# Router products from raw transposes, and the third pass routed earlier, in a macaron block with a top-1 mixture of experts

## What was changed

- The router products are made from transposes of the raw rows x. Once, at the start, TensorE makes the column mean of the router weights and VectorE subtracts it from them; since (x − mean)·rstd·Wr = rstd·(x·(Wr − column mean)), VectorE multiplies the product by rstd and then adds br, one instruction more in each pass. The transposes wait for x and no longer for the normalised rows, which are made behind them (new entries `rows` in ORDER) for the experts alone. This holds in all four passes.
- In the first and the last pass the deviation is computed once for all 16 columns instead of for eight and eight.
- In the last pass ScalarE makes normalised rows 0 to 7 and all high halves, GpSimd rows 8 to 15; VectorE made rows 8 to 15 and two of the four high halves before.
- VectorE's order: in the first pass the low halves of the rows are spread over the ranking and the low parts of W1 come behind the index, with `split_b2` ahead of them. In the third pass choice, ranking and index stand ahead of the coefficient slices from step 64 on, with a scan half-step beside every second of their instructions; the low halves are spread over the ranking; 14 pairs are copied among the steps of the second scan and one is copied during the last pass's ranking, where it was 9 among the steps.
- TensorE's order: pairs 0 and 1 of the third pass go ahead of the slot gates, pairs 0 to 14 ahead of the last pass's norm, against 0 to 12 with the norm between 12 and 14; 6 scatters instead of 9 stand ahead of the last gathers on GpSimd.

```diff
@@ -62,18 +62,19 @@
-DVE_ROWS = {(0, 1), (1, 0), (1, 1), (3, 1), (PASSES, 0), (PASSES, 1)}
-LOGITS_AT = 14
-HIGH_BY_DVE = {1: G4, PASSES - 1: G4 // 2}
-LAST_BEFORE = 9
+DVE_ROWS = {(0, 1), (1, 0), (1, 1), (PASSES, 0), (PASSES, 1)}
+POOL_ROWS = {(PASSES - 1, 1)}
+WHOLE = {0, PASSES - 1}
+LOGITS_AT = 15
+LAST_BEFORE = 6
...
     ("norm", 0, 0), ("norm", 0, 1), ("norm", 0, 2), ("norm", 0, 3),
-    ("logits", 0), ("gate", 0), ("rank", 0), ("inverse", 0),
+    ("logits", 0), ("rows", 0, 0, G4), ("gate", 0), ("rank", 0), ("inverse", 0),
     ("tiles", 0, 0, 1), ("slot_gates", 0), ("tiles", 0, 1, 11), ("norm", 1, 0), ("tiles", 0, 11, 12), ("norm", 1, 1), ("tiles", 0, 12, 13),
@@ -83,16 +84,18 @@
     ("norm", 2, 0), ("norm", 2, 1), ("norm", 2, 2), ("norm", 2, 3),
-    ("logits", 2), ("proj", 1, 1), ("gate", 2), ("outputs", 1, 0), ("rank", 2), ("inverse", 2), ("slot_gates", 2), ("outputs", 1, 1),
-    ("tiles", 2, 0, 5), ("outputs", 1, 2), ("tiles", 2, 5, 10), ("outputs", 1, 3), ("outputs", 1, 4), ("post", 1),
-    ("tiles", 2, 10, 13), ("norm", 3, 0), ("norm", 3, 1), ("tiles", 2, 13, LOGITS_AT), ("norm", 3, 2), ("norm", 3, 3),
-    ("logits", 3), ("tiles", 2, LOGITS_AT, 15), ("rank", 3), ("tiles", 2, 15, 18), ("inverse", 3),
-    ("tiles", 2, 18, NS), ("gate", 3), ("tiles", 3, 0, 1), ("slot_gates", 3), ("tiles", 3, 1, NS),
+    ("logits", 2), ("rows", 2, 0, G4), ("proj", 1, 1), ("gate", 2), ("outputs", 1, 0), ("rank", 2), ("inverse", 2),
+    ("tiles", 2, 0, 2), ("slot_gates", 2), ("tiles", 2, 2, 3), ("outputs", 1, 1), ("tiles", 2, 3, 8),
+    ("outputs", 1, 2), ("tiles", 2, 8, LOGITS_AT), ("outputs", 1, 3), ("outputs", 1, 4), ("post", 1),
+    ("norm", 3, 0), ("norm", 3, 1), ("norm", 3, 2), ("norm", 3, 3), ("logits", 3), ("rows", 3, 0, 2),
+    ("tiles", 2, LOGITS_AT, LOGITS_AT + 1), ("tiles", 2, LOGITS_AT + 1, 17), ("rows", 3, 2, G4), ("rank", 3),
+    ("tiles", 2, 17, 20), ("inverse", 3),
+    ("tiles", 2, 20, NS), ("gate", 3), ("tiles", 3, 0, 1), ("slot_gates", 3), ("tiles", 3, 1, NS),
 ]
-LOGITS_IN = {0: 0, 2: NS % 2, PASSES - 1: LOGITS_AT % 2}
+LOGITS_IN = {0: 0, 2: NS % 2, PASSES - 1: (LOGITS_AT + 1) % 2}
...
@@ -361,9 +368,10 @@
-            load_x(0)
-            sp.dma_start(wr[:], wr_in).then_inc(small_loaded, 16)
-            sp.dma_start(br[:, 0, :], br_in.broadcast_to([P, E])).then_inc(small_loaded, 16)
+            load_x(0, range(2))
+            sp.dma_start(wr[:], wr_in).then_inc(wr_loaded, 16)
+            load_x(0, range(2, G4))
+            sp.dma_start(br[:, 0, :], br_in.broadcast_to([P, E])).then_inc(br_loaded, 16)
             sp.dma_start(w1_raw, w1_in).then_inc(w1_loaded, 16)
...
@@ -462,6 +471,15 @@
+            def last_rows():
+                pool.wait_ge(scale_ready[PASSES - 1], 1)
+                for n in range(8, NB):
+                    ins = pool.tensor_scalar(xn[1][:, n, :], x[1][:, n, :], mv[:, n, 0:1], rstd[:, n:n + 1],
+                                             ALU.subtract, ALU.mult)
+                    if n % 4 == 3:
+                        ins.then_inc(last_rows_by_pool, 1)
@@ -474,6 +492,7 @@
             scatters(2, 0, LAST_BEFORE)
+            last_rows()
             gathers(3)
@@ -490,27 +509,39 @@
-            def four_columns(use, h, k):
+            def centre_weights():
+                pe.wait_ge(wr_loaded, 16)
+                pe.matmul(y_ps[0][:, 0:E], mean_of, wr[:], start=True, stop=True).then_inc(wr_centred, 1)
+            def four_columns(use, rows):
                 g = use[2]
-                wait_rows(pe, k, g)
                 bank = fill(use)
                 for j in range(4):
-                    ins = pe.transpose(bank[:, j * P:(j + 1) * P], xn[h][:, 4 * g + j, :], ident[:])
+                    ins = pe.transpose(bank[:, j * P:(j + 1) * P], rows[:, 4 * g + j, :], ident[:])
                 ins.then_inc(shared_filled, 1)
             def norm(p, g):
-                four_columns(("norm", p, g), p % H, p)
-                if g and p in (0, 2):
+                if p < H:
+                    pe.wait_ge(x_loaded[p][g], 16)
+                else:
+                    n = use_of[("post", p % H, g)]
+                    pe.wait_ge(shared_drained[n % 2], n // 2 + 1)
+                four_columns(("norm", p, g), x[p % H])
+                if g and p in LOGITS_IN:
                     four_logits(p, g - 1, h_ps[LOGITS_IN[p]])
             def columns(h, g):
-                four_columns(("columns", h, g), h, PASSES + h)
+                wait_rows(pe, PASSES + h, g)
+                four_columns(("columns", h, g), xn[h])
...
                 if (p, g) == (0, 0):
-                    pe.wait_ge(small_loaded, 32)
+                    pe.wait_ge(wr_centred, 2)
+                if (p, g) == (PASSES - 1, 0):
+                    pe.wait_ge(gelu_done[p - 1], LOGITS_AT * FC)
                 k = use_of[("norm", p, g)]
@@ -519,9 +550,7 @@
                 if p in LOGITS_IN:
-                    for g in range(G4) if p == PASSES - 1 else (G4 - 1,):
-                        ins = four_logits(p, g, h_ps[LOGITS_IN[p]])
-                    ins.then_inc(logits_ready[p], 1)
+                    four_logits(p, G4 - 1, h_ps[LOGITS_IN[p]]).then_inc(logits_ready[p], 1)
                 else:
...
@@ -715,21 +745,20 @@
                 act.activation(xhl[h][:, 4 * g:4 * g + 4, 0, :], xn[h][:, 4 * g:4 * g + 4, :],
-                               ACT.Copy, scale=X_SCALE).then_inc(last_high_by_act if p == PASSES - 1 else high_ready[p], 1)
+                               ACT.Copy, scale=X_SCALE).then_inc(high_ready[p], 1)
...
-                h = p % H
-                if g % 2 == 0 and (p, g // 2) not in DVE_ROWS:
-                    normalise(h, p, g // 2)
-                if p in (0, 2):
+                four_columns(("norm", p, g), p % H)
+            def rows(p, lo, hi):
+                for g in range(lo, hi):
+                    if g % 2 == 0 and (p, g // 2) not in DVE_ROWS | POOL_ROWS:
+                        normalise(p % H, p, g // 2)
                     high(p, g)
-                four_columns(("norm", p, g), h)
-                if p == PASSES - 1 and g == G4 - 1:
-                    for k in range(HIGH_BY_DVE[p], G4):
-                        high(p, k)
-                if p == 0 and g == G4 - 1:
+                if p == 0:
                     act.wait_ge(w1_loaded, 16)
...
@@ -910,17 +939,25 @@
-                    dve.scalar_tensor_tensor(shift[:, eight(j)], mv[:, eight(j), 0], -1.0, r, ALU.mult, ALU.mult)\
+                    dve.scalar_tensor_tensor(shift[:, some], mv[:, some, 0], -1.0, r, ALU.mult, ALU.mult)\
                        .then_inc(scale_ready[k], 1)
...
+                if k in WHOLE:
+                    if k >= H:
+                        for g in range(G4):
+                            yield from rows(g)
+                    for j in range(2):
+                        yield from moments(j, k < H)
+                    yield from deviation(slice(0, NB))
+                    return
                 yield from moments(0)
                 if by_turns:
-                    yield from both(deviation(0), moments(1))
+                    yield from both(deviation(eight(0)), moments(1))
                 else:
-                    yield from deviation(0)
+                    yield from deviation(eight(0))
                     yield from moments(1)
-                yield from both(deviation(1), iter(first_rows))
+                yield from both(deviation(eight(1)), iter(first_rows))
...
@@ -978,7 +1015,8 @@
                     dve.wait_ge(consts_ready, 1)
-                    dve.wait_ge(small_loaded, 32)
+                    dve.wait_ge(br_loaded, 16)
+                dve.wait_ge(scale_ready[p], scaled(p, 1))
@@ -988,13 +1026,14 @@
                 ins = dve.tensor_tensor(logit[:], bank[:, 0:NB * E].rearrange("p (n e) -> p n e", e=E),
-                                        br[:].broadcast_to([P, NB, E]), ALU.add)
+                                        rstd[:].rearrange("p (n o) -> p n o", o=1).broadcast_to([P, NB, E]), ALU.mult)
                 if p in LOGITS_IN:
...
                     own(use)
+                yield from link(dve.tensor_tensor(logit[:], logit[:], br[:].broadcast_to([P, NB, E]), ALU.add))
                 yield from link(dve.tensor_reduce(top[:, :, 0], logit[:], AX, ALU.max))
@@ -1237,6 +1276,11 @@
+            def centre_weights():
+                dve.wait_ge(wr_centred, 1)
+                dve.tensor_tensor(wr[:], wr[:], y_ps[0][:, 0:E], ALU.subtract).then_inc(wr_centred, 1)
...
@@ -1278,32 +1327,26 @@
             run_beside(slices(1, 32, 64, coefficients, matrices), steps_1, 1)
-            run_beside(norm(2), steps_1, 1, 2)
-            run_beside(chain(low(2), choose(2)), steps_1, 1)
-            advance(steps_1, 4)
-            run_beside(chain(slices(1, 64, 96, coefficients, matrices), place(2), index(2), pair_gates(2), slot_sums(2),
-                             slices(1, 96, TH, coefficients, matrices)), steps_1, 1)
```

(83 more changed lines are left out.)

## What the kernel has to compute

```python
def _layernorm(x, axis=-1, eps=1e-05):
    m = jnp.mean(x, axis=axis, keepdims=True)
    v = jnp.var(x, axis=axis, keepdims=True)
    return (x - m) / jnp.sqrt(v + eps)
...
        logits = x @ Wr + br
        idx = jnp.argmax(logits, axis=-1)
        probs = jax.nn.softmax(logits, axis=-1)
        gates = jnp.take_along_axis(probs, idx[..., None], axis=-1)[..., 0]
...
        for ei in range(e):
            h = jax.nn.gelu(xf @ W1[ei] + b1[ei], approximate=False)
            y = h @ W2[ei] + b2[ei]
            mask = (idxf == ei).astype(xf.dtype)
            out = out + y * (gf * mask)[:, None]
...
        def step(x, inp):
            A_t, S_t, d_t, F_t = inp
            z = x[:, :M]
            y = x[:, M:]
            z_new = d_t * (S_t * z - DT * A_t * S_t * y)
            y_new = d_t * (DT * S_t * z + S_t * y)
            x_new = jnp.concatenate([z_new, y_new], axis=-1) + F_t
            return (x_new, x_new)
```

## Where the time went without the edit

| what | before |
| --- | --- |
| median of three runs | 426.56 us |
| the profiled execution: its own time, its span | 426.88 us, 424.9 us |
| busy, TensorE matmul | 313.2 us (74%) |
| busy, TensorE weight load | 249.2 us (59%) |
| busy, VectorE | 279.4 us (66%) |
| busy, ScalarE | 210.3 us (50%) |
| busy, GpSimd | 130.8 us (31%) |
| chain that ended last, by engine | PE 50%, DVE 28%, ACT 7%, issue 5%, DMA 4%, POOL 3% |

### Profiler output for the unedited kernel

One profiled execution on the slowest core, in us unless ns is written; L12 is line 12 of the kernel. 1 busy time (PEld: TensorE's weight loads), 2 busy tenths in 40 slices (PEclk: granted clock), 3 DMA queues, 4 the chain that ended last, 5 costly groups with the idle time before them and its releaser, 6 DMA issues.

```text
span 424.9 us, 9586 instructions
## 1 busy us (share of the span) xinstructions
PE 313.2 (74%) x2636; PEld 249.2 (59%) x2636; DVE 279.4 (66%) x1384; ACT 210.3 (50%) x581; POOL 130.8 (31%) x150
## 2 busy tenths in 40 slices
PE   0821999988848798992594378047998789799990
PEld 0720999976833387961243362026787679689880
DVE  5688476355295999789889989988627765411110
ACT  1740677346427975523750445007454725777660
POOL 2006745227740014430000000067011114775441
PEclk9999999788875999997598558659999889999997
DMA  6992324002530001012001130023003211321110
GB/s 224 353 318 78 101 66 131 21 20 69 150 113 0 1 9 40 30 62 65 2 0 50 50 101 0 1 74 105 21 14 107 70 56 45 108 83 46 32 32 19
DMA packets 29312, 30.47 MB, mean 72 GB/s; under 512 B 4048, under 2 KB 24784, under 8 KB 29008
## 3 DMA queue, kind: packets, MB, share of 16 engines
q1 hardware_dynamic: 24144, 17.28, 12.9%
q0 software_dynamic: 5120, 12.59, 10.0%
HBM read 17.27 MB, written 12.58 MB: 70 GB/s over the span
## 4 chain that ended last, share of the span: by engine, by line
PE 50%; DVE 28%; ACT 7%; issue 5%; DMA 4%; POOL 3%; DVEq 1%; POOLq 0%; SPq 0%; ACTq 0%
PE y_ps L603 19%; PE h_ps L588 5%; DVE state L1221 4%; PE h_ps L590 4%; DVE step_pf L1217 4%; PE h_ps L589 4%; PE h_ps L517 3%; DVE stats L891 3%; PE shared L499 3%; PE y_ps L599 3%; ACT xn L708 3%; PE shared L654 2%; PE shared L641 2%; DVE in_lane L1043 2%; PE xT_ps L572 1%
## 5 line engine op out<-in xcount | busy, mean ns | idle before, releaser
L769 ACT ACTIVATE hT<-h_ps,b 128x128 f32<-128x128 f32 x368 | 105.0, 368 | 74.1 <-PE h_ps L590 74.1
L603 PE MATMUL y_ps<-w,hT 128*128 (+1 forms) x736 | 111.2, 296 | 0.2 <-ACT hT L769 0.2
L603 PEld LDWEIGHTS y_ps<-w,hT 128*128 128x128 f32 x736 | 93.3, 199 | 6.9 <-ACT hT L769 0.3
L588 PE MATMUL h_ps<-xT,w 128*128 (+1 forms) x368 | 72.3, 227 | 8.8 <-ACT xT L759 6.7
L590 PE MATMUL h_ps<-xT,w 128*128 (+1 forms) x368 | 72.6, 228 | 0.0
L589 PE MATMUL h_ps<-xT,w 128*128 (+1 forms) x368 | 72.2, 227 | 0.0
L446 POOL DMA_INDIRECT fetched<-x_rows,from_row x32 | 31.0, 968 | 100.0 <-DVE from_row L1065 90.9
L499 PE MATMUL shared<-ident,xn 128*128 128x128 f32 x96 | 22.7, 385 | 43.4 <-ACT xn L708 38.4
L1221 DVE TENSOR_REDUCE state<-step_pf 128x16 f32<-128x48 f32 x256 | 51.1, 199 | 3.8
L1217 DVE TENSOR_TENSOR step_pf<-step_m,state 128x32 f32<-128x32 f32 x256 | 48.0, 187 | 4.2
L588 PEld LDWEIGHTS h_ps<-xT,w 128*128 (+1 forms) x368 | 37.5, 102 | 12.6 <-ACT xT L759 5.7
(11 more groups left out here) (131 smaller groups left out, 533.8 us busy)
## 6 DMA issues: line engine op xcount, KB each, us to landing
x_rows<-x SPq DMA_DIRECT2D x16, 256.0 KB, 2.7
x_rows<-xhl SPq DMA_DIRECT2D x16, 256.0 KB, 2.7
x<-x_in SPq DMA_DIRECT2D x8, 256.0 KB, 5.5
step_pf<-w_in SPq DMA_DIRECT2D x1, 2048.0 KB, 9.7
w<-w_in SPq DMA_DIRECT2D x1, 2048.0 KB, 10.0
x<-new_rows SPq DMA_DIRECT2D x8, 256.0 KB, 4.3
fetched<-x_rows,from_row POOLq DMA_INDIRECT x32, 2.8
out_w<-out_w_in SPq DMA_DIRECT2D x1, 256.0 KB, 8.5
```

Source lines behind the costliest of these rows:

```text
L588: pe.matmul(o, high, x_high, start=True, stop=False)
L603: ins = pe.matmul(y_ps[i % 2][:, 0:D], hT[i % 2][:, c * P:(c + 1) * P], flat[:, bass.ds(e * F + c * D, D)], start=False, stop=(c == FC - 1))
L769: act.activation(hT[i % 2][:, c * P:(c + 1) * P], h_ps[i % 2][:, c * P:(c + 1) * P], ACT.Gelu, bias=b1[:, bass.ds(e * FC + c, 1)], scale=1 ...
```

## Measured

Change in run time: +2.1%.

| | before | after |
| --- | --- | --- |
| median of four runs | 425.97 us (424.57 to 427.95) | 435.19 us (433.38 to 436.80) |
| ratio to before, 95% interval | | 1.0212 [1.0151, 1.0273] |
| the profiled execution: its own time, its span | 426.88 us, 424.9 us | 434.57 us, 432.5 us |
| busy, TensorE matmul | 313.2 us | 319.1 us |
| busy, VectorE | 279.4 us | 277.6 us |

What follows compares the result with a forecast made beforehand. The prediction took one routing chain to bound the start and a nearly full TensorE to bound the kernel from 281.74 us. It summed 5 + 5 + 13 = 23 us off 426.56 us to 403.5 us, range 395 to 415 us.

Steps and rivals of the forecast that it cites:

- Start 5 us earlier: Kernel start: products from raw transposes run beside the moments, so the choice comes some 7 us earlier, counted as 5 us.
- Third pass's slot gates 8 us earlier on top of that: Scan two: routing ahead of the slices and beside fewer steps brings the slot gates of 281.74 us some 8 us forward.
- VectorE's idle time at the end of scan two absorbs the postponed steps: End of scan two: VectorE's 11.9 idle us take the postponed steps and extra copies; output transposes gain 5 us beyond the start's.
- The 48.8 us between the last output transposes and the last slot gates shrink by 13 us: Last pass: eight pairs, 16 us, are left, the routing chain of about 33 us becomes the limit, 13 us less.
- GpSimd's rows and the postponed steps as the danger, for 432 us: Scan two and last pass: both prove slow, VectorE limits, gathers wait with eight pairs as cover; 432 us, chance slower 0.04.

## Afterwards

### Why the prediction was wrong

23 us less were forecast, 403.5 us, and 9.2 us more were measured, 435.2 us against 426.0.

**The main cause.** The change lets VectorE come to the third pass's ranking early, but leaves the matmuls that it reads (the ranking product, entry `("rank", 2)` of ORDER) late in TensorE's order. Their input is ready at 245.9 us; they start at 258.83 us, behind the second projection of scan two, which waits 3.6 us in all for ScalarE, which makes the normalised rows and high halves first, and behind one output chunk. VectorE waits 11.8 us for them. It works through one list in order, so it also does no scan steps and no slices in this time. With this product alone moved right behind the router products, the kernel took 424.1 us instead of 435.2 us, and the last scan step, the last index and the end all came 11 to 12 us earlier. That is more than the whole loss of 9.2 us (425.97 to 435.19 us), though it leaves the kernel only 0.6% faster than before. That VectorE does nothing else while it waits agrees with the Trainium skill, page "PSUM — Partial Sum Buffer", section "Engine vs sequencer instructions": the queues of ScalarE, VectorE and GpSimd are strictly first in, first out, and matmuls start and complete in program order.

**A second cause of its own.** Beside the third pass's routing only every second instruction has a scan half-step, so the scan falls behind; TensorE waits 3.3 us for step 96 at an output chunk (the matmuls that read the states of 32 steps), and VectorE then 6.9 us for a pair that stands behind this chunk. With a half-step beside each instruction, and the ranking product left late, the kernel took 430.4 us. With both put right it took 420.3 us, on a chip where the kernel before took 427.4 us: 1.9% faster, where 5.4% had been forecast for the change.

Step by step:

- *Start 5 us earlier: right.* The choice of the first pass starts at 15.93 instead of 23.50 us (7.6 us where 7 were forecast), and 5.7 us of it are still there at the start of scan two. In the trace the router products no longer wait for the normalised rows. The other edits of the first pass (one deviation for all columns, W1's low parts behind the index) are in the same figures.
- *Third pass's slot gates 8 us earlier on top of that, since its routing stands ahead of the slices: this step failed.* They were put at 268.7 us (281.74 − 5 − 8) and came at 284.0, a miss of 15.3 us. The order of VectorE's instructions was followed, and its sum of work is indeed no larger; what was not asked is where the matmuls that this work reads stand on TensorE. Before, the slices of steps 64 to 95 stood ahead of the ranking: the input was ready at 256.0 us, the product started at 264.16 and VectorE came to it at 266.36, so the trace of before had no wait there to warn. With the product early, the gates come about 11 us sooner. The other 4 us lie between index and gates, as far as the traces tell: the same change puts pairs 0 and 1 ahead of the slot gates on TensorE, where they wait for the gathered rows, so that the gates follow the index by 12.0 us instead of 4.8. With the slices taken out from between the two on VectorE the gates came no sooner. This part is no loss as such, as two pairs are done by then.
- *VectorE's idle time at the end of scan two absorbs the postponed steps: wrong.* The idle time was real (11.9 us in the 20 us from 300 us on), but it lay behind the point where TensorE needs step 96 (the output chunk that reads it started at 299.79 us before), and 8.7 us of it behind 310 us, with the scan's last step started at 309.85 us. Steps can be postponed only as far as their first reader allows. With the half-steps put back the last output transposes came at 326.65 instead of 330.83 us; with the product put right alone, at 318.95 us. They had been put at 309.7 us.
- *The 48.8 us between the last output transposes and the last slot gates shrink by 13 us: right in direction, mis-sized.* They became 44.0 us, 4.8 us less; the routing chain was sized at some 33 us and the stretch at 36. From the last pass's choice to its index the chain took 20.6 us, where it took 14.3 us before. Five pairs fewer are 10 us less work, but TensorE was busy only 6.03 us of the ten from 341 us on, at a mean granted clock of 0.69 of full speed, and from 341.6 to 363 us it waited 5.7 us for VectorE's copies of pairs, for which it did not wait at all before. The chain of choice, ranking and index takes the place of the pairs as the limit, and it has the same fault: its ranking product stands behind two pairs whose GELUs stand behind ScalarE's rows. Moving that product too brought the last index 1.5 us earlier and 424.1 down to 421.0 us, 0.85% by the ratios to the kernel before on each chip. The rest of this step's miss was not taken apart.
- *GpSimd's rows and the postponed steps as the danger, for 432 us: half wrong.* The 432 us lie near the measured 435.2 us, but that is mostly luck: the wait that cost most was not in this rival, and the steps cost 4 to 6 us. GpSimd's rows take 6.58 us, but the gathers wait for the index, which comes 14 us after them. With VectorE making them again the kernel took 435.4 us, no different.

The chance of 0.93 for a faster kernel left out the question that decided: whether TensorE makes what the earlier instructions read.

The misses add up so in the profiled executions: the output transposes came at 330.8 us and were put at 309.7 (21.1 us), the stretch to the last slot gates was 8.2 us longer than put, and what follows 1.2 us longer, 30.5 us together. The runs account for 11.1 us by the ranking product, for another 4 to 6 us by the steps, and for some 3.6 us (0.85%) by the second ranking product, of which the traces show 1.5 us. The remaining 10 to 13 us were not taken apart by a run, and their cause stays open. With the third pass's product and the steps put right, the last output transposes came at 315.5 us, still 5.8 us later than put, and the last slot gates 44.5 us after them, still 8.7 us more than put. Nor was a kernel run with the raw transposes alone; that the start, with all its edits, gains 5.7 us is read from the two traces at equal instructions.

### What to carry to other kernels

When an engine's work is moved forward, move every operand's producer with it: for each instruction that comes earlier, look up where the product it reads stands in the other engine's list, and what that one waits for. The trace of the kernel before shows no wait at this place, since other work covers the distance; the test is the time at which the producer starts (264.16 us, 8 us after its input), not the wait. Filling the gap with the coefficient slices of steps 64 to 95, as before the change, did not help here (436.9 us), because the chain behind the product (index, gather, pairs) stayed late; moving one product ahead of four entries of the list gave 11 us. And work that is postponed has to be done by the time its first reader on another engine comes to it, however idle its own engine is later.

### What the runs showed of the hardware

TensorE's granted clock was low in the stretches that waits had emptied: in the changed kernel it was 0.64 of full speed from 260 to 270 us and 0.50 from 270 to 280 us, where the matmuls were busy 0.59 and 1.64 us of ten, and 0.69 from 341 to 351 us, where they were busy 6.03. The eight second-layer matmuls of a pair take 1.16 us where the granted clock is 1.00 (2.4 GHz; 284 to 296 us) and 2.07 us where it is 0.50 (1.2 GHz, the lower level; 347.4 to 349.6 us). The first pair behind the emptied stretch took 1.67 us for them (282 to 284 us, clock 0.67). So a wait on another engine is paid again in part in the first pair behind it. The kernel before has such a stretch too (0.50 from 270 to 280 us, busy 0.59 of ten), so this does not explain the difference of the two.

GpSimd needs 796 ns (the median of eight) for a 128x128 f32 subtract-and-multiply, VectorE about 270 ns (2.14 us for eight). While GpSimd made its rows, VectorE's subtraction of two SBUF tiles (logit and top) took 432 ns, against 291 ns at the same place with the rows on VectorE; a reduction with one input stayed at 286 ns. The Trainium skill, page "SBUF — State Buffer", section "SBUF: two separate sides", has the two engines share one port pair under an exclusive lock, which a VectorE instruction with two SBUF inputs also takes. The lengthened instruction agrees with it, and it was worth 0.14 us. Another with two SBUF inputs in the same 6.6 us, the comparison that makes the one-hot table, took 0.70 us with the rows on either engine, so that the lock shows only in part of such instructions here.
